# Macaron layer on eight cores: expert routing rebuilt, with other buffers, another order of units, and weights carried in the gathered rows

### Which function is being tuned?

```python
def _L0_ffn_ref(x, router_w, router_b, w1, b1, w2, b2, sw1, sb1, sw2, sb2):   # E, K, H = 64, 8, 256; ES, HS = 2, 2048
    xf = x.reshape(-1, d_)
    probs = softmax(xf @ router_w + router_b)
    tw, ti = jax.lax.top_k(probs, K)
    tw = tw / jnp.sum(tw, axis=-1, keepdims=True)
    # routed: for every expert e, acc += cw_e[:, None] * (silu(xf @ W1 + B1) @ W2 + B2),
    #         cw_e = tw where ti == e, else 0
    # shared: sum over 2 MLPs of silu(xf @ SW1 + SB1) @ SW2 + SB2
    return (routed + shared).reshape(b_, s_, d_)

x = x + 0.5 * ffn(layernorm(x))          # "f = 0" below
x = x + landmark_attention(layernorm(x)) # 64 landmarks, softmax of q and k over the 1024 values
x = x + 0.5 * ffn(layernorm(x))          # "f = 1" below, same weights
```

### What was edited?

- First layernorm: 8 row buffers (ub) in place of 3, transposes turn over 3 PSUM banks instead of one, logits over four areas instead of one, and the statistics of group g+1 and later groups are listed before the normalising of group g (LNR is split from LNS). Two of the three memsets go.
- Slots: the 8 FIND steps (three DVE operations of 1024 columns each) become one masked sum and 16 MAX8 (POS); VPOS uses fewer, wider matmuls.
- INV: the compares of 1024 and 1536 columns and ACT's multiply become 16 `tensor_scalar` for each of the 16 token tiles, one for each of 8 columns and each matrix.
- Weights: each row of u_dram gets 64 more bytes with the token's 8 experts and 8 weights; every gathered tile picks its weight out of them (one small DVE operation in T), M2's copy out of PSUM multiplies by it, and COMB only adds.
- Order: beside the routing stand 11 units (f = 0) and 36 (f = 1) instead of 64 and 64, so 197 and 172 in the loops of tiles instead of 144. Casts: 2 at the first routing, 12 + 10 in the attention, 8 at the second routing, instead of 0, 9 + 7 and 16.

```diff
     def route(f):
-        return ([("CNT", f), ("END", f), ("VPOS", f), ("WSEL", f)]
-                + [("FIND", f, k) for k in range(TOPK)]
-                + [("SLOT", f), ("CWT", f, 0), ("CWT", f, 1)]
-                + [("INV", f, t) for t in range(NT)] + [("TIDX", f)])
+        inv = [("INV", f, t) for t in range(NT)]
+        return ([("WTS", f), ("CNT", f), ("CWD", f), ("VPOS", f), ("POS", f), ("CWT", f, 0), ("CWT", f, 1)]
+                + inv[:2] + [("END", f)] + inv[2:4] + [("WSEL", f)] + inv[4:] + [("TIDX", f)])
...
-        for g in range(4 if f == 0 else 0):
-            plan.append(("LNS", 0, g))
-            plan.extend(("LNA", 0, t) for t in range(4 * g, 4 * g + 4))
-            plan.append(("LOG", f, g))
-            plan.append(("TOP", f, g))
+        if f == 0:
+            def lna(g):
+                return [("LNR", 0, g)] + [("LNA", 0, t) for t in range(4 * g, 4 * g + 4)]
+
+            plan.extend([("LNS", 0, 0), ("LNS", 0, 1)] + lna(0))
+            plan.extend([("LNS", 0, 2)] + lna(1))
+            plan.extend([("LNS", 0, 3), ("LOG", 0, 0)] + lna(2))
+            plan.extend([("LOG", 0, 1), ("TOP", 0, 0)] + lna(3))
+            plan.extend([("LOG", 0, 2), ("TOP", 0, 1), ("LOG", 0, 3), ("TOP", 0, 2), ("TOP", 0, 3)])
         plan.append(("CASTS", f))
-        cast(0 if f == 0 else 16)
-        per = 2 if f == 0 else 2
+        cast(2 if f == 0 else 8)
         for it in route(f):
             plan.append(it)
+            if it[0] == "VPOS":
+                per = 3 + f
+            elif it[0] == "INV":
+                per = 2 if f else it[2] % 2
+            else:
+                per = 0
             for u in rest[:per]:
                 unit(u)
...
-        cast(9)
+        cast(12)
...
-        cast(7)
+        cast(10)
...
-    ub = [view(UBO + 2048 * i, 2048) for i in range(3)]
+    ub = [view(o + 2048 * i, 2048) for o in (UBO, SWO + 32768) for i in range(4)]
...
+    def lnp(ln, t):
+        if ln == 0 and t % 3:
+            return p01[:, (t % 3 - 1) * 512:(t % 3) * 512].bitcast(BF16)
+        return p6[:, :].bitcast(BF16)
...
+                elif k == "WTS":
+                    f = it[1]
+                    for b in range(8):
+                        e.wait_ge(d_u[b], 32 * (f + 1))
+                    e.wait_ge(dve_ext, f + 1)
+                    e.dma_start(out=u_dram.rearrange("(t p) d -> p t d", p=128)[:, :, D // 2:UW // 2],
+                                in_=r3(ext.bitcast(I32), 16)).then_inc(d_ext, 16)
...
-                elif k == "FIND":
-                    f, kk = it[1:]
-                    e.wait_ge(pe_v, f + 1)
-                    e.wait_ge(v_, own)
-                    e.tensor_tensor(out=r3(oh, 64), in0=i64.unsqueeze(1).to_broadcast([128, NT, 64]),
-                                    in1=r3(ixf, 8)[:, :, kk:kk + 1].to_broadcast([128, NT, 64]),
-                                    op=ALU.is_equal).then_inc(v_, 1)
-                    own += 1
-                    e.wait_ge(v_, own)
-                    e.tensor_tensor(out=oh, in0=oh, in1=p01[:, :], op=ALU.mult).then_inc(v_, 1)
-                    own += 1
-                    e.wait_ge(v_, own)
-                    e.tensor_reduce(out=r3(slotf, 8)[:, :, kk], in_=r3(oh, 64), axis=AX.X, op=ALU.add).then_inc(v_, 1)
-                    own += 1
...
+                elif k == "POS":
+                    f = it[1]
+                    e.wait_ge(pe_v, f + 1)
+                    e.scalar_tensor_tensor(out=posm, in0=p01[:, :], scalar=1.0, in1=M, op0=ALU.add, op1=ALU.mult).then_inc(dve_pos, 1)
+                    e.wait_ge(dve_pos, f + 1)
+                    for t in range(NT):
+                        ins = e.max(out=slotf[:, t * 8:t * 8 + 8], in_=posm[:, t * 64:t * 64 + 64])
...
                 elif k == "INV":
...
-                    e.tensor_tensor(out=r3(Bm[t % 2], 128), in0=i128h.unsqueeze(1).to_broadcast([128, 8, 128]),
-                                    in1=lof[:, t * 8:t * 8 + 8].unsqueeze(2).to_broadcast([128, 8, 128]),
-                                    op=ALU.is_equal).then_inc(dve_lo, 1)
-                    e.tensor_tensor(out=r3(Am[t % 2], NTP), in0=i192h.unsqueeze(1).to_broadcast([128, 8, NTP]),
-                                    in1=hif[:, t * 8:t * 8 + 8].unsqueeze(2).to_broadcast([128, 8, NTP]),
-                                    op=ALU.is_equal).then_inc(dve_inv, 1)
+                    for kk in range(TOPK):
+                        e.tensor_scalar(out=Bm[t % 2][:, kk * 128:kk * 128 + 128], in0=i128h, scalar1=lof[:, t * 8 + kk:t * 8 + kk + 1],
+                                        scalar2=cf32[:, C_TOKV + t:C_TOKV + t + 1], op0=ALU.is_equal, op1=ALU.mult)
+                    for kk in range(TOPK):
+                        ins = e.tensor_scalar(out=Am[t % 2][:, kk * NTP:kk * NTP + NTP], in0=i192h,
+                                              scalar1=hif[:, t * 8 + kk:t * 8 + kk + 1], scalar2=None, op0=ALU.is_equal)
+                    ins.then_inc(dve_inv, 1)
...
+                elif k == "T":
+                    f, j = it[1:]
+                    n = f * NTL + j
+                    e.wait_ge(d_xg[n % 3], 16 * (n // 3 + 1))
+                    e.scalar_tensor_tensor(out=wjk[:, (n % 4) * 8:(n % 4) * 8 + 8], in0=xge[n % 3][:, 0:8],
+                                           scalar=wexp[:, j:j + 1], in1=xge[n % 3][:, 8:16], op0=ALU.is_equal, op1=ALU.mult,
+                                           accum_out=wsc[:, n % 4:n % 4 + 1]).then_inc(dve_ws, 1)
...
-                        e.tensor_copy(out=yt[n % 2][:, dc * 512:dc * 512 + 512], in_=p01[:, dc * 512:dc * 512 + 512]).then_inc(dve_y, 1)
+                        e.tensor_scalar(out=yt[n % 2][:, dc * 512:dc * 512 + 512], in0=p01[:, dc * 512:dc * 512 + 512],
+                                        scalar1=wsc[:, n % 4:n % 4 + 1], scalar2=None, op0=ALU.mult).then_inc(dve_y, 1)
...
-                    e.scalar_tensor_tensor(out=xt(t), in0=ybk[c % NCG], scalar=wts[:, c:c + 1], in1=xt(t),
-                                           op0=ALU.mult, op1=ALU.add).then_inc(dve_cb, 1)
+                    e.tensor_tensor(out=xt(t), in0=ybk[c % NCG], in1=xt(t), op=ALU.add).then_inc(dve_cb, 1)
```

More of the change, by code:

```diff
@@ L265, in build_nc @@
     ws = [view(o, 8192) for o in (WSO, W1O, SWO + 32768, UBO)]
-    xg = [view(XGO + 2048 * i, 2048) for i in range(3)]
+    xg = [view(XGO + 2 * UW * i, 2 * UW) for i in range(3)]
+    xge = [view(XGO + 2 * UW * i + 2 * D, 64, F32) for i in range(3)]
     xgT = [view(XTO + 2048 * i, 2048) for i in range(2)]
@@ L311, in build_nc @@
     d_sw = [sem(f"d_sw{i}") for i in range(NSW)]
-    d_cast, d_u = sem("d_cast"), [sem(f"d_u{i}") for i in range(3)]
+    d_cast, d_u, d_ext = sem("d_cast"), [sem(f"d_u{i}") for i in range(8)], sem("d_ext")
     d_xg = [sem(f"d_xg{i}") for i in range(3)]
@@ L338, in build_nc, with ubn, ub_last @@
     sw_slot, sw_fill = sw_place()
+    def ubn(ln, t):
+        return t % 4 if ln == 1 else t % 8
+    def ub_last(ln, t):
+        if t >= (4 if ln == 1 else 8):
+            return ln, t - (4 if ln == 1 else 8)
+        if ln == 1:
+            return 0, 8 + t
+        return (1, 12 + t) if ln == 2 and t < 4 else (ln - 2, 8 + t)
     k1_before = {g: sum(1 for it in plan[:plan.index(("LOG", 1, g))] if it[0] == "K1") for g in range(4)}
@@ L429, in _ @@
                         e.wait_ge(dve_tidx, f + 1)
[L430 to L433, removed]
+                        e.wait_ge(d_ext, 16 * (f + 1))
+                        for i in range(8):
+                            e.wait_ge(d_u[i], 32 * (f + 1))
                     if j >= 3:
                         e.wait_ge(pe_tr, tr["T", f, j - 3])
-                    e.indirect_dma_start(out=xg[n % 3], out_offset=None, in_=u_dram,
+                        e.wait_ge(dve_ws, n - 2)
+                    e.indirect_dma_start(out=xg[n % 3].bitcast(I32), out_offset=None, in_=u_dram,
                                          in_offset=bass.IndirectOffsetOnAxis(ap=tidx[:, j:j + 1].bitcast(U32), axis=0),
@@ L503, in _ @@
                 k = it[0]
-                if k in ("LNA", "T", "KT", "QT", "CWT", "WSEL") and tr[it] > 1:
+                if k == "LNA" and it[1] == 0:
+                    if tr[it] > 3:
+                        e.wait_ge(act_tr, tr[it] - 3)
+                elif k in ("LNA", "T", "KT", "QT", "CWT", "WSEL"):
                     e.wait_ge(act_tr, tr[it] - 1)
@@ L828, in _ @@
                     a = ln * NT + t
[L829 to L832, removed]
+                    b = ubn(ln, t)
+                    if a >= 8:
+                        lp, tp = ub_last(ln, t)
                         e.wait_ge(pe_tr, tr["LNA", lp, tp])
[L834 to L837, removed]
+                        e.wait_ge(d_u[b], 32 if ln else 16)
+                        if ln == 2 and t >= 8:
+                            e.wait_ge(d_u[b], 48)
+                    e.tensor_scalar(out=ub[b], in0=xt(t), scalar1=mv[:, 2 * t:2 * t + 1], scalar2=rstd[:, t:t + 1],
```

(33 more changed lines are left out.)

114 lines of the change are left out of this document (65 added, 49 removed).

### What did one profiled run look like?

How to read it: one execution, slowest core, us unless ns; L and a number is a source line. 1 busy time by engine, 2 the same in 40 slices (tenths; PEclk the granted TensorE clock), 3 DMA queues, 4 the chain that set the end, 5 groups by cost and what they waited for, 6 DMA issues and landing times.

```text
span 3536.8 us, 52127 instructions; the slowest of 8 cores (3449.6 to 3536.8 us)
## 1 busy us (share of the span) xinstructions
PE 2349.0 (66%) x17734; PEld 1337.9 (38%) x17734; DVE 1362.2 (39%) x1950; ACT 972.1 (27%) x1686; POOL 1193.1 (34%) x1194
## 2 busy tenths in 40 slices
PE   1666677777778776451589357641889888988542
PEld 1332344454445443120234133220555555555210
DVE  3453123232233224667322245430333333333667
ACT  2221233333333332110113132110344444444000
POOL 3001333344344434545000000000444554454665
PEclk9988799898999988776799668885999999999776
DMA  7002999789888997859999727999888887788887
GB/s 182 20 0 33 195 224 221 185 209 217 203 203 211 222 209 201 264 190 251 119 113 116 104 48 96 113 108 175 279 259 291 257 248 245 242 250 281 283 309 275
DMA packets 209096, 676.68 MB, mean 191 GB/s; under 512 B 66219, under 2 KB 66795, under 8 KB 189520
## 3 DMA queue, kind: packets, MB, share of 16 engines
q0 software_dynamic: 144160, 447.23, 61.5%
q1 hardware_dynamic: 64688, 226.11, 16.7%
HBM read 1058.68 MB, written 284.16 MB: 380 GB/s over the span
## 4 chain that ended last, share of the span: by engine, by line
PE 38%; DMA 25%; issue 13%; DVE 10%; another core or an unknown queue 7%; ACT 4%; POOL 1%; DVEq 0%; SPq 0%; ACTq 0%; POOLq 0%
PE p L485 34%; DMA y_dram<-arena 11%; DMA arena<-w,widx 6%; DMA arena<-u_dram,tidx 4%; PE p L499 4%; DVE x_sb L978 2%; DVE arena L969 2%; DMA u_dram<-arena 2%; DMA arena<-y_dram,sidx 2%; DVE st L811 2%; DMA arena<-wbf,widx 1%; ACT uT L713 1%; DVE arena L945 1%; ACT arena L749 1%
## 5 line engine op out<-in xcount | busy, mean ns | idle before, releaser
L485 PE MATMUL p<-arena 128*128 128x128 bf16 (+5 forms) x10392 | 1370.8, 288 | 453.7 <-DMA arena<-w,widx 112.1
L485 PEld LDWEIGHTS p<-arena 128*128 128x128 bf16 (+2 forms) x10392 | 783.4, 102 | 1035.9 <-issue 677.9
L969 DVE COPY arena<-p 128x512 f32<-128x512 f32 x764 | 493.6, 686 | 1086.0 <-DMA y_dram<-arena 624.7
L499 PE MATMUL p<-cbf_sb,arena 128*128 128x128 bf16 x3440 | 301.2, 238 | 449.7 <-DVE arena L837 266.0
L485 PE MATMUL p<-uT,arena 128*128 128x512 bf16 x2048 | 521.3, 407 | 92.3 <-ACT arena L734 66.3
L436 POOL DMA_INDIRECT arena<-u_dram,tidx x382 | 383.6, 1004 | 462.9 <-PE p L499 306.6
L749 ACT ACTIVATE arena<-p,b1sel 128x128 bf16<-128x128 f32 x764 | 238.9, 363 | 990.6 <-PE p L485 795.1
L741 ACT COPY arena<-p 128x1024 bf16<-128x1024 bf16 x382 | 386.5, 1012 | 182.8 <-PE p L499 176.7
L499 PEld LDWEIGHTS p<-cbf_sb,arena 128*128 128x128 bf16 x3440 | 240.4, 107 | 468.4 <-issue 468.1
L460 POOL DMA_INDIRECT arena<-y_dram,sidx x256 | 321.3, 1255 | 251.4 <-DVE x_sb L978 135.9
L960 DVE SCALAR_TENSOR_TENSOR x_sb<-p,x_sb 128x512 f32<-128x512 f32 x256 | 175.9, 689 | 515.0 <-PE p L485 461.5
(11 more groups left out here) (104 smaller groups left out, 727.5 us busy)
## 6 DMA issues: line engine op xcount, KB each, us to landing
y_dram<-arena SPq DMA_DIRECT2D x382, 512.0 KB
wbf<-w POOLq DMA_DIRECT2D x32, 2048.0 KB, 135.5
arena<-sw POOLq DMA_DIRECT2D x128, 256.0 KB
x_sb<-x SPq DMA_DIRECT2D x4, 2048.0 KB, 20.7
u_dram<-arena SPq DMA_DIRECT2D x32, 256.0 KB, 2.6
out<-x_sb SPq DMA_DIRECT2D x16, 512.0 KB
arena<-u_dram,tidx POOLq DMA_INDIRECT x382
arena<-y_dram,sidx POOLq DMA_INDIRECT x256
```

The lines of the kernel that those rows point to most:

```text
L485: return e.matmul(out=out, lhsT=lhsT, rhs=rhs, start=start, stop=stop, skip_group_check=True)
L499: ins = e.transpose(out=dst[:, dk * 128:dk * 128 + 128], in_=src[:, dk * n:dk * n + n], identity=idn)
L969: e.tensor_copy(out=yt[n % 2][:, dc * 512:dc * 512 + 512], in_=p01[:, dc * 512:dc * 512 + 512]).then_inc(dve_y, 1)
```

### How long did it take before?

| what | value |
|---|---|
| time, median of 3 runs | 3568.62 us (3523.07 to 3617.32) |
| profiled execution: span of the slowest core (core 1) | 3536.8 us |
| spans of the 8 cores | 3449.6 to 3536.8 us |
| PE busy, mean | 2349.0 us, 66% |
| DVE / ACT / POOL busy | 1362.2 / 972.1 / 1193.1 us |
| mean granted clock of TensorE, cores 0 to 3 / 4 to 7 | 0.866 / 0.825 |
| DMA moved by the core | 676.68 MB |

### Did it help?

The edit saved 6.4% of the run time.

The changed kernel took 3298.78 us (median of 4 runs, 3289.56 to 3378.08) against 3592.97 us before (4 runs, 3523.07 to 3649.48). In some executions of either kernel the cores of one die run at a lower granted clock and the time is a few per cent longer, and the ratios leave these out (the shortest before was 3523.07 us, and three of the four after lie between 3289.56 and 3301.32 us). So the ratio is 0.9363, with a 95% interval of 0.9338 to 0.9387: it is faster by 6.4%. The profiled execution has a span of 3294.6 us on its slowest core (core 5), against 3536.8 us.

A forecast was written before the change was run, and what follows sets the result against it. It took group-to-group layernorm waits, units beside the first routing and casts on GpSimd's queue in the second as limits; -50 - 146 + 100 - 135 + 75 = -156 turns 3569 into about 3413 us, range 3325 to 3495.

The forecast's parts named there:

- first layernorm: Layernorm before the first routing: waits from group to group, 132 us; overlapped it should need some 80 us, minus 50.
- first routing: Routing before the first loop: 53 of 64 units leave, so 226 us becomes about 80 us, minus 146.
- first loop: Loop after the first routing: receives 53 units, 180 us of work into 248 us of TensorE idle time; plus 100.
- combine and attention: Stage before the second routing: 113 us of free DMA time takes six casts of 116 us, so little is lost.
- second routing: Routing after attention: with 8 fewer casts at 19.4 us each it could end 155 us sooner; taken as minus 135.
- second loop: Loop after the second routing: 28 units, 95 us of work, where TensorE idles only 100 of 805 us; plus 75.
- the price of a unit: TensorE work moved out of the routings: a unit is 8 matmuls of 423 ns, 3.4 us.
- what the loops give back: Both loops: units moved in cost 100 us of 180 in the first and 75 of 95 in the second.
- Weights in the rows hardly count: Weights carried in the gathered rows, with the scaled eviction and the plain add: claimed to hardly count, no size given.
- So little is lost: Last stretch of attention: DMA share 0.45 in 205 us leaves 113 us free for six moved casts (116 us).

### Why was the prediction right in its direction and too small?

The forecast was 3413 us, 156 us less than before, with 3325 to 3495 us as the range; 3298.78 us was measured, below it. As ratios to the 3568.62 us it started from, the forecast was 0.956 and the range 0.932 to 0.979; the measured ratio of 0.936 lies inside, near the lower end. The stages sum to 246 us less. The 90 us between 156 and 246 are the 118 us that the two loops did not take back, and 22 us from the layernorm, the second routing and the second combine, less the 20 us by which the first routing and the 30 us by which the attention came out worse.

| term | forecast | measured |
|---|---|---|
| first layernorm | -50 | -57 |
| first routing | -146 | -126 |
| first loop | +100 | +43 |
| combine and attention | 0 | +30 |
| second routing | -135 | -142 |
| second loop | +75 | +14 |
| second combine | 0 | -8 |

(The two first rows are windows of core 1, 132 to 75 us and 217 to 91 us; the others are medians of the cores. The forecast took the first routing as 226 us, to 358; its end is the first gather, at 349. Its -135 for the second routing was 155 less 20 for what the attention would lose.)

**The main cause, as forecast.** Two stages waited for something other than their own chain. In the first routing it was the 64 units of the shared MLPs, laid between its steps on TensorE; 53 of them left. With 64 put back beside it in the changed kernel, the first gather came 106 us later, at 272.3 instead of 165.9 us, and the kernel took 3425 us instead of 3299. In the second routing it was the 16 casts, for which the first gathers had to wait. With the casts alone put back, that stage went from 147.6 to 303.3 us, with 170.86 us in which the core had nothing to do, and the kernel took 3369 us. The layernorm adds 57 us: with its old order put back alone the first gather came 31 us later. The forecast had the limit right, and its 19.4 us for a cast too. It did not see that in the changed kernel the row gathers would wait for the store of the carried weights, which lands as the casts end (150.5 us with 8 casts, 307.6 us with 16); that cost little, since the gathers of weights wait for the casts anyway (through by 2137 us on core 1, the store at 2138).

**What failed: the price of a unit.** The prediction took a unit of 8 matmuls as 8 times 423 ns, the mean of their records in the trace, so 3.4 us, and 180 us for 53 units and 95 us for 28. But the same row (first 400 us, core 1) says 280 matmuls and 73.4 us busy, which is 262 ns each: the records of neighbouring matmuls overlap, so their mean is not their spacing. With 53 units put back beside the first routing, they cost 2.0 us each. The Trainium skill, "TensorE: Matmul & The Clock Gate", section "Step-by-step: what each phase is for", says the same of the engine: the next matmul fills while the last one drains, so a stream is spaced by its columns alone while a single one carries its latency too. The trace agrees: 423 ns a record, 262 ns in the stream, at a granted clock of 0.88 in the first routing. The Trainium skill, "Perfetto Trace Analysis", section "Identifying the Most-Contended Engine", warns against judging by TensorE's matmul busy time how close it is to its limit. The prediction did that for the second loop, where it counted 100 idle us; on core 1 TensorE was busy 720 of 834 us there, and with 28 units more the stage grew by 14 us. Whether TensorE had more room than its idle time shows, no run here decides.

The same price hides in the first routing, whose forecast came close by luck. Its 80 us were 37 us for the 11 units that stay and 45 us for a serial part on DVE. It measured 91 us. At 2.0 us the 11 units are 22 us, so the rest is some 69 us (an estimate from these two numbers), and DVE alone was busy for 64.4 us: one term was too large and the other too small.

**What failed with it: what the loops give back.** The prediction let the units that move into the loops of tiles cost 56% of their work as time in the first loop and 79% in the second, +175 us in all. At 2 us each the added work was 106 and 56 us, and the loops grew by 43 and 14. With 64 units back beside the routing the first loop shrank by 21 us only, 0.4 us for a unit; with the order alone changed in the kernel before, it grew by 34 us, 0.6 us for a unit. TensorE had idle time there, 255 of 1030 us before and 210 of 1065 after (core 1). Before, it waited 112.1 us of that for the gathers of weights, and DVE waited 382.8 us for the stores of y_dram (361.2 us after). That the units run inside such waits is the likely reading; no run changed the waits to show it.

**"Weights in the rows hardly count."** The forecast put the carried weights and the scaled eviction at nothing. Not quite. With as many units in it as before, the first loop was still 21 us longer (1051.8 against 1030.5 us), and DVE was busy 59 to 70 us more in each loop. The runs don't part the weight pick, the slower eviction and the longer rows. The order alone, in the kernel before, which has the units but not the weights, made the first loop 1064.0 us, against 1073.2 us with both: by this pair the weights cost 9 us. So 9 to 21 us, of which the lower end is within the spread of such a stage.

**"So little is lost" in the attention.** The forecast sent six casts into idle DMA time at the attention's end. The stage has 30 us more. Its idle DMA time did take the six casts, but not without a price: the load of the Q weights stands behind 12 casts instead of 9, and TensorE waits 31.4 us for it (core 1), a wait that shows neither before nor with the casts back; and the stores of normalised rows take a median of 64.3 us to land, against 2.6 us before. Here the change's row buffers counted, which the prediction priced only for the first layernorm. With the order alone and 3 buffers this stage took 818.3 us, 91 us more than before; in the changed kernel with 4 buffers instead of 8 it took 803.4 us, with 8 it takes 756.6.

**How the parts add up.** The order of units and casts alone brings 3474 us, ratio 0.982 (0.967 to 0.997), by its middle not a third of the gain. The rest came with the other parts: first gather from 263.2 to 165.9 us (57 us the layernorm, of which the order is about 32, and some 40 us the new routing operations; from the changed kernel with 64 units back, 272.3 against 349.1 us, these come to 20), second routing from 199.7 to 147.6 us, combine and attention from 818.3 to 756.6 us (47 of these 62 us are the step from 4 to 8 row buffers). Of the routing operations the masked maximum is the one that should count, as it puts 3.3 us of DVE work (1.2 and 2.1 us) in place of three groups of 9.8 us, but no run put it back alone. The narrow compares do not count: with the wide ones back the first gather moved by 2 us.

**What stays open.** With 64 units back, combine and attention took up to 850.4 us on four of the cores and 748.6 to 777.9 us on the others, most of it in the first combine and in waits that the trace doesn't name. Nor do the runs say what the second loop's 28 units cost by themselves, since the carried weights came with them.

### What carries over to other kernels?

Price a matmul in a stream by the group's busy time over its count, not by the mean of its records: here 262 against 423 ns, and every term that used it was too large by 1.6. Work laid into a serial chain cost its full length there, and a fifth to a third of it in a loop that waits on transfers (2.0 us a unit against 0.4 to 0.6), so it belongs in the loop; the second loop took its 28 units for 14 us even with TensorE 86% busy. When bulk copies are moved into a stage with idle DMA time, look at every transfer there whose landing someone waits for, and give those more buffers at the same time (47 us here). A small store that gates the next stage would be better ahead of the copies; no run tried that, and here it would gain little while the gathers of weights wait for the copies themselves.

### What did the runs show of the hardware?

- A store on SyncE's queue is as slow as the DRAM-to-DRAM casts that run beside it on GpSimd's. The 128 KB store of the weight columns landed in 3.1 us with no cast beside it, in 39.9 us with 2, in 150.5 us with 8 and in 307.6 us with 16, some 19 us for each cast. The 16 stores of 256 KB inside the attention took a median of 2.6 us before (the last cast was issued at 1817 us there, the first of these stores at 1953) and 64.3 us after, both on core 1, with the last two numbers of each row the size and the median to landing:

```profile
u_dram<-arena SPq DMA_DIRECT2D x16, 256.0 KB, 2.6
```

```profile
u_dram<-arena SPq DMA_DIRECT2D x16, 256.0 KB, 64.3
```

- A DVE compare of 128 columns of fp16 against a scalar for each partition, with a second operation, took 236 ns of busy time (30.2 us for 128); eight of them, 1.89 us, take longer than one two-tensor compare of all 1024 columns (1.22 us). Eight of 192 columns with one operation (24.7 us for 128, so 1.54 us) take less than one two-tensor compare of 1536 columns (1.75 us).
- DVE's eviction of 128x512 fp32 from PSUM took 686 ns as a copy and 745 ns as a multiply by a scalar for each partition.
